# Input projection of a scan stage: float32 operands in place of split halves

## The edit

The projection's products take `m.WIN` and `m.HT` as they stand, in float32, one product in place of three. The split of h (a ScalarE copy and a VectorE subtraction for each batch), the split of the weights, their six tiles and the waits on them go away. All else stays.

```diff
-        HTS = [Halves(mem, f"mb_hts{u}", P, N) for u in range(2)]
-        WS = Halves(mem, "mb_in_w", P, 640)
...
                     bank = bank_of(b, k)
-                    pe.wait_ge(S("ht_low"), b + 1)
-                    h = HTS[b % 2]
                     if k < 3:
                         g = ORDER[k]
-                        in_halves(pe, bank[:, :], WS.at(slice(256 + 128 * g, 384 + 128 * g)), h.at(ALL), True, True)\
-                            .then_inc(S("xbc_product"), 1)
+                        pe.matmul(bank[:, :], m.WIN[:, 256 + 128 * g:384 + 128 * g], m.HT[:, b * N:(b + 1) * N],
+                                  start=True, stop=True).then_inc(S("xbc_product"), 1)
                     else:
                         for t in range(2):
-                            at = (2 * (k - 3) + t) * P
-                            mm = in_halves(pe, bank[:, INNER * t:INNER * t + INNER], h.at(slice(at, at + P)),
-                                           WS.at(slice(0, INNER)), True, True)
+                            at = b * N + (2 * (k - 3) + t) * P
+                            mm = pe.matmul(bank[:, INNER * t:INNER * t + INNER], m.HT[:, at:at + P], m.WIN[:, 0:INNER],
+                                           start=True, stop=True)
                         mm.then_inc(S("z_product"), 1)
...
-                def ht_high(b):
-                    if b >= B:
-                        return
-                    wait(act, S("z_product"), 2 * (b - 1))
-                    act.activation(HTS[b % 2].high[:, :], m.HT[:, b * N:(b + 1) * N], ACT.Copy).then_inc(S("ht_high"), 1)
...
-                act.activation(WS.high[:, :], m.WIN[:, 0:640], ACT.Copy).then_inc(S("w_high"), 1)
-                ht_high(0)
...
-                ht_high(1)
...
-                    if q == 0:
-                        ht_high(2)
-                    elif c == 3:
-                        ht_high(b + 3)
+                    if c == 3:
                         seg_rows(b + 2)
...
-                def ht_low(b):
-                    if b >= B:
-                        return
-                    dve.wait_ge(S("ht_high"), b + 1)
-                    wait(dve, S("z_product"), 2 * (b - 1))
-                    dve.tensor_tensor(HTS[b % 2].low[:, :], m.HT[:, b * N:(b + 1) * N], HTS[b % 2].seen, ALU.subtract)\
-                       .then_inc(S("ht_low"), 1)
...
-                dve.wait_ge(S("w_high"), 1)
-                dve.tensor_tensor(WS.low[:, :], m.WIN[:, 0:640], WS.seen, ALU.subtract)
-                ht_low(0)
...
-                ht_low(1)
...
-                    if c == 1:
-                        ht_low(b + 2)
-                        if b >= 2:
-                            stats(b - 2)
+                    if c == 1 and b >= 2:
+                        stats(b - 2)
```

## What the kernel has to compute

```python
def mamba2_block(x, W_in, conv_w, conv_b, dt_bias, A_log, D, norm_w, W_out, W_lin, b_lin):
    zxbcdt = x @ W_in                       # 128 -> 256 (z) + 384 (xBC) + 4 (dt)
    z, xBC, dt = jnp.split(zxbcdt, [D_INNER, D_INNER + CONV_DIM], axis=-1)
    xp = jnp.pad(xBC, ((0, 0), (D_CONV - 1, 0), (0, 0)))
    conv = conv_b + sum((xp[:, k:k + L, :] * conv_w[:, k] for k in range(D_CONV)))
    xBC = jax.nn.silu(conv)
    ...
    Y = (Y_diag + Y_off + xh * D[:, None]).reshape(Bsz, L, D_INNER)
    Y = Y * jax.nn.silu(z)
    Y = Y * jax.lax.rsqrt(jnp.mean(Y * Y, axis=-1, keepdims=True) + EPS) * norm_w
    out = Y @ W_out
    return out @ W_lin + b_lin
x = x + _L0_ffn_ref(_layernorm(x, axis=-1), ...)
```

## Where the time went without the edit

| | |
|---|---|
| time, median of 3 runs | 655.24 us (654.75 to 655.78) |
| profiled execution's own time | 655.11 us |
| its span on the slowest core (cores 648.7 to 653.3) | 653.3 us |
| TensorE matmul (PE) busy | 587.9 us, 90% |
| VectorE (DVE) busy | 490.2 us, 75% |
| ScalarE (ACT) busy | 443.8 us, 68% |
| GpSimd (POOL) busy | 388.8 us, 60% |
| the scan, first and last projection | about 199.8 to 479.8 us of the span |

### One profiled run, no edit

How to read it: one execution, slowest core, us unless ns; L and a number is a source line. 1 busy time by engine, 2 the same in 40 slices (tenths; PEclk the granted TensorE clock), 3 DMA queues, 4 the chain that set the end, 5 groups by cost and what they waited for, 6 DMA issues and landing times. The chain is left out here.

```text
span 653.3 us, 15397 instructions; the slowest of 8 cores (648.7 to 653.3 us)
## 1 busy us (share of the span) xinstructions
PE 587.9 (90%) x4849; PEld 475.3 (73%) x4849; DVE 490.2 (75%) x1491; ACT 443.8 (68%) x923; POOL 388.8 (60%) x532
## 2 busy tenths in 40 slices
PE   3499898989975889999999999999998879996998
PEld 3398787879864667777777877787776357795776
DVE  3668877788868678999999999999987684923233
ACT  1388786878827878888898888888884233310564
POOL 3145463645331478999999999999999381501000
PEclk9779998999987899999999999999999789998799
DMA  8643211000000000000000000000000000000001
GB/s 231 164 116 83 68 50 42 2 3 2 2 1 24 14 5 12 12 12 12 13 12 12 11 12 7 7 12 12 13 9 2 2 1 1 2 2 1 1 4 29
DMA packets 17472, 16.54 MB, mean 25 GB/s; under 512 B 5320, under 2 KB 11440, under 8 KB 17392
## 3 DMA queue, kind: packets, MB, share of 16 engines
q1 hardware_dynamic: 15760, 15.29, 8.7%
q10 hardware_dynamic: 1632, 0.27, 0.3%
HBM read 12.67 MB, written 0.79 MB: 21 GB/s over the span
## 5 line engine op out<-in xcount | busy, mean ns | idle before, releaser
L1278 DVE SCALAR_TENSOR_TENSOR mb_conv<-mb_b_proj,conv_w,mb_conv 128x511 f32<-128x511 f32 (+1 forms) x141 | 104.2, 743 | 6.5 <-ACT mb_conv L1059 3.9
L580 PE MATMUL gat_b_o<-gat_wh,gat_probs_t 128*128 128x128 f32 x512 | 69.8, 279 | 1.2 <-ACT gat_probs_t L684 1.1
L580 PEld LDWEIGHTS gat_b_o<-gat_wh,gat_probs_t 128*128 128x128 f32 x512 | 63.2, 194 | 2.7 <-ACT gat_probs_t L684 2.1
L332 POOL TENSOR_TENSOR rstd<-rstd,minus_half 128x4 f32<-128x4 f32 x16 | 16.9, 1055 | 77.1 <-DVE rstd L429 77.1
L1228 POOL TENSOR_TENSOR mb_y_gated<-mb_y,mb_z 128x256 f32<-128x256 f32 x64 | 47.7, 746 | 16.4 <-DVE mb_y L1325 16.4
L1290 DVE TENSOR_TENSOR mb_seg_exp<-mb_seg_exp,mb_xh 128x512 f32<-128x512 f32 x64 | 52.6, 821 | 4.3 <-ACT mb_seg_exp L1092 4.3
L1199 POOL TENSOR_TENSOR mb_xdt<-mb_xh,dt 128x256 f32<-128x256 f32 x64 | 45.8, 715 | 16.1 <-ACT mb_xh L1104 16.1
L947 PEld LDWEIGHTS mb_b_y<-mb_xdt,mb_seg_exp 128*64 128x64 f32 x1024 | 40.5, 137 | 17.2 <-issue 15.3
L1203 POOL TENSOR_TENSOR mb_xd<-mb_xh,d_wide 128x256 f32<-128x256 f32 x64 | 52.8, 825 | 0.0
L1092 ACT ACTIVATE mb_seg_exp<-mb_b_seg 128x512 f32<-128x512 f32 x64 | 38.4, 600 | 18.9 <-PE mb_b_seg L911 18.7
L947 PE MATMUL mb_b_y<-mb_xdt,mb_seg_exp 128*64 128x64 f32 x1024 | 50.0, 228 | 0.0
(11 more groups left out here) (317 smaller groups left out, 1802.5 us busy)
## 6 DMA issues: line engine op xcount, KB each, us to landing
x_turned<-in_x_turned SPq DMA_DIRECT2D x16, 256.0 KB, 3.8
X<-in_x_rows SPq DMA_DIRECT2D x16, 256.0 KB, 4.8
mb_ct<-mb_xbc SPq DMA_DIRECT2D x16, 128.0 KB, 2.2
seg_rows_in<-cum_rows SPq DMA_DIRECT2D x128, 2.0 KB
neg_mask<-in_adj SPq DMA_DIRECT2D x4, 256.0 KB, 7.8
w<-in_L_ffn_W SPq DMA_DIRECT2D x2, 512.0 KB
seg_rows_in<-cum_rows SPq DMA_DIRECT2D x64, 4.0 KB
w<-in_L_ffn_Wo SPq DMA_DIRECT2D x1, 512.0 KB
```

The lines of the kernel that those rows point to most:

```text
L580: mm = pe.matmul(b_o[u][:, t * P:(t + 1) * P], PT[t % 2][:, s, :], WH[b % RING][:, s, 0:128], start=(s == 0), stop=(s == T - 1))
L1278: op = dve.scalar_tensor_tensor(out=dst, in0=bank_of(b, k)[:, 0:N - back], scalar=m.CW[:, g, 3 - back:4 - back], in1=dst, op0=ALU.mult, op ...
```

## A guess before measuring

The prediction took TensorE to set the scan's pace: 655.2 us + 12.4 for longer products - 2.5 at the start - 1.5 for relieved VectorE and ScalarE = 663.6, said as 663.5 us, range 658 to 667.5.

## Measured

Run time went up by 1.2%.

The changed kernel takes 662.60 us (median of 4 runs, 661.58 to 664.06) against 655.51 us: the ratio is 1.0118, with a 95% interval of 1.0096 to 1.0139. It is slower by 7.1 us; 663.5 us had been forecast.

The account below looks back on a forecast made before the run.

Parts of the forecast that it names:

- The product's length: Projection products on TensorE: 0.86 us in float32 against 0.705 for three passes, 0.155 us more each, 12.4 us over 80.
- The gain at the start: Start of the scan: the first products no longer wait for the low half; 2.5 us counted as given back.
- the 6 us of waits: TensorE's waits for the low half: 3.13 us at the first product, 2.92 us at the first of the second batch.
- The relief of VectorE and ScalarE later on: Each loses one pass per batch (0.68 us on VectorE); not the limit, but results reach TensorE sooner: 1.5 us back.
- TensorE sets the pace: In the scan TensorE has 100.00 us of work in 100, so a product's changed length reaches the end nearly whole.
- The other side: GpSimd-VectorE loop sets the scan's pace; longer products fill TensorE's hidden gaps, relieved VectorE speeds it: 651 us; faster given 0.08.

## Afterwards

### Why the forecast of 663.5 us held, and where its reasons did not

The main cause of the 7.1 us is TensorE's longer projection product: 0.86 us in float32, from start to start, against 0.705 us for three rounded passes of 0.235 us. With the products alone changed and the split of h and weights kept, the scan took 12.7 us longer (323.19 against 310.52 us, means over the cores) and the kernel 668.2 us against 654.6. Dropping the split then gave back 5.6 us of the scan (317.63). The forecast had 12.4 us of cost and 4.0 us given back.

- **The product's length, forecast at +12.4 us for 80 products.** Right. The scan with the products alone was 12.7 us longer, and the time from one batch to the next grew from 17.91 to 18.69 us, by 0.78 us, which is five times 0.155.

- **The gain at the start, forecast at 2.5 us.** Right in size, in part by luck. With float32 products the start of the scan (its first GpSimd memset to its first state product) took 25.81 us with the split kept and 23.39 without it, 2.4 us. But the first number is a mean of five cores with 24.9 to 25.5 us and three with 26.9 to 27.1 us, whose granted clock was 0.50 to 0.55 between 215 and 220 us, against 0.66 to 0.99 on the five. Against the five alone the gain is 1.7 us. The forecast's reason for counting less than the 6 us of waits, that other work goes on there, held: in the changed kernel the first transposes of the scan waited 2.65 us for ScalarE's silu:

```profile
213.39 0.44 PE L919 MATMUL mb_b_x<-ident,mb_xbc 128*128 128x128 f32 x2 [2.65 <-ACT mb_xbc L1067]
```

- **The relief of VectorE and ScalarE later on, forecast at 1.5 us.** Mis-sized, and its reason was too vague. With float32 products the chunks (from the first state product to the last) took 286.14 us with the split and 283.04 without, 3.1 us. Once the batches have settled, one takes 0.10 to 0.11 us less (18.58 against 18.69 us), some 1.1 us over 11 of them. The other 2.0 us lie in the first three batches, which were 0.76, 0.94 and 0.29 us longer with the split; VectorE's subtraction took 0.86 to 1.23 us there in place of 0.68, which explains a part. In the settled batches it is one wait: with the split kept, the first product of each batch started 0.15 us after VectorE's subtraction for that batch ended. Product by product on one core, 0.10 us of the difference lie at that first product and nearly nothing elsewhere. The forecast had called VectorE no limit here. The wait showed almost no idle time, since the records of TensorE's earlier work reach over it.

- **"TensorE sets the pace", from 100 us busy in 100.** Right only for longer products. With one pass left out of three, TensorE had 18.8 us less to do and the time moved from 654.6 to 653.5 us; with one pass more it moved to 677.6 us. The time from one batch to the next was 17.91 us before and 17.78 us with two passes. So TensorE and the rest of the chunk loop were balanced to within about 0.13 us a batch: both lengthenings cost at least their whole length, the shortening gave back almost nothing. Full busy time could not tell the two apart. The Trainium skill, "Perfetto Trace Analysis", section Identifying the Most-Contended Engine, calls matmul busy share a poor measure of how close a kernel is to its roofline. The traces agree: over 265 us of the scan TensorE was busy for 262 us before and for 254 with a third of the projection's passes left out, at almost the same pace.

- **The other side, a loop of GpSimd and VectorE that absorbs the longer products, 651 us.** Its first half was nearly true: some limit other than TensorE's work stood 0.13 us a batch below. Its second half was not, because a limit just below the present pace leaves no gap to absorb anything. What sets that limit is not settled. With two passes TensorE waited 14.1 us for GpSimd's gate and 5.9 us for VectorE's residual sum, and both engines were busy for 92 to 93% of the stretch; no run changed either of them alone.

### To carry to other kernels

When an engine shows 100% and others 91 to 95%, ask for each direction separately: here a cost added to the full engine was paid in full, one taken away returned almost nothing, and leaving out one pass showed in a single run how far the next limit was. A split into halves can cost more than its passes: here the product that needs the last half was tied to the engine that makes it. Look for such ties by the distance between the end of one engine's instruction and the start of the other's in every round (0.15 us in all 14 batches looked at here), since they need not show as idle time, as TensorE's did not here.

### What the runs showed of the hardware

The same VectorE subtraction (128 x 512, both inputs in SBUF) took 0.68 us in the kernel before and 1.24 us in the kernel with a fourth pass, where it started 0.04 us after a GpSimd addition of 128 x 256. This cost 0.56 us in each of the later batches, and the GpSimd multiplication behind it took 1.07 us in place of 0.61. The Trainium skill, "SBUF — State Buffer", section Who interferes with whom, states that a VectorE instruction with two SBUF inputs contends with a GpSimd instruction that reads SBUF. The traces agree with that, over all 528 of these subtractions on the eight cores of the five kernels that make them. In 144 of them a GpSimd addition was already running and had 0.24 to 0.71 us left: the subtraction ended 0.54 to 0.56 us after the addition did, whatever was left. In 120 the subtraction began first: it took 0.68 us, and the addition took 0.91 to 1.28 us in place of 0.73. So of these two instructions the one that began first kept its length and the other waited. No run changed the overlap alone.

Moving TensorE's work by a fraction of a microsecond can thus change which instructions of other engines meet, and a change can cost more than its own length: 5 x 0.235 us of passes became 1.73 us in a batch.
